# Gating rows straight from x with the affine folded into the weights, one-hot rows by small operations, and eleven dense units in the first stage

### What is the reference?

```python
x_norm = (x - m) * rsqrt(v + LN_EPS) * g_in + b_in          # rows of x
logits = x_norm @ Wn + bn
y_soft = softmax(logits + gumbel(u))
hard = one_hot(argmax(y_soft), 2)
gate = (hard + y_soft - y_soft)[:, 1]                        # 0 or 1 per node
view2 = (adj * gate[:, None] * gate[None, :]) @ x_norm
fusion_gate = sigmoid(concat([x_norm, view2]) @ Wg + bg)
fused = fusion_gate * (x_norm @ W1 + b1) + (1 - fusion_gate) * (view2 @ W2 + b2)
out0 = layernorm(fused + x, g_out, b_out)
```

### What was edited?

ScalarE forms the gated row from x itself, with gate\*rstd as scale and gate\*(-mean\*rstd) as bias, for 127 columns; column 127 holds the gate. The two GpSimd passes over every row go. Since a normalized row sums to zero, a 128x128 matrix FOLD (g_in on the diagonal, minus its last element in the last row, b_in in the last column) multiplied once into the weights of view2 gives the same products. The one-hot rows are made by twelve operations on single tiles per chunk, from bf16 counters, in place of four with broadcast operands. The dense units begin at step 4 in place of 7, and eleven in place of eight lie in the loop. The order of stores, of the gates and of some later units is moved with it.

```diff
-GATE_ORDER = (0, 1, 3, 4, 2, 5, 6, 7, 8, 9, 10, 11)
+GATE_ORDER = (0, 3, 4, 1, 2, 5, 6, 7, 8, 9, 10, 11)
...
-OWN_AFTER = 2
+OWN_AFTER = {7: 3, 12: 4}
 LOOP = 24
-LAG = 7
-DENSE_BEFORE = 8
+LAG = 4
+DENSE_BEFORE = 11
...
-PAIR_UNITS = (5, 4, 5, 4, 5, 4, 5, 4)
+PAIR_UNITS = (5, 4, 5, 4, 4, 5, 5, 4)
...
-GATE_AFTER = 3
+GATE_AFTER = (3, 2, 2, 2, 2, 3)
...
             for n in range(3, RING):
                 load_a(n)
-            for k in range(1, 6):
+            for n in range(RING, NCH):
+                store_gated(n - 5)
+                load_a(n)
+            for k in range(NCH - 5, NCH):
                 store_gated(k)
-            load_a(6)
-            for n in range(7, NCH):
-                store_gated(n - 1)
-                load_a(n)
-            store_gated(NCH - 1)
...
-            def affine_pre(k):
-                tiles = slice(k * BLK, (k + 1) * BLK)
-                pool.wait_ge(S["pre_y"], BLK * (k + 1))
-                if k == 0:
-                    pool.wait_ge(S["norm_rows"], 32)
-                g.tensor_tensor(PICK[:, tiles, :], v4(YB[k % YS][:, :]), b4(GINR[:, :]), ALU.mult).then_inc(S["rows_read"], 1)
-                pool.wait_ge(S["rows_read"], k + 1)
-                g.tensor_tensor(PICK[:, tiles, :], PICK[:, tiles, :], b4(BINR[:, :]), ALU.add).then_inc(S["rows"], 1)
...
-                    if kind == "selected" and n == IN_GROUP[f][-4] and m % 2 == 0:
+                    if kind == "selected" and n == IN_GROUP[f][-8 if f == WIDE else -4] and m % 2 == 0:
...
             def gated(k):
                 act.wait_ge(S["gates"], k // 2 + 1)
-                act.wait_ge(S["rows"], k + 1)
                 for t in range(BLK):
-                    cell = PICK[:, k * BLK + t, :]
-                    a.activation(cell, cell, ACT.Copy, scale=GATE[:, k * BLK + t:k * BLK + t + 1]).then_inc(S["xgf"], 1)
+                    at = k * BLK + t
+                    a.activation(PICK[:, at, 0:P - 1], xin(k)[:, t * P:t * P + P - 1], ACT.Identity,
+                                 bias=GSHIFT[:, at:at + 1], scale=GSCALE[:, at:at + 1]).then_inc(S["xgf"], 1)
...
-                v.tensor_tensor(gate, top, lg[:, :, 1], ALU.subtract).then_inc(S["gates"], 1)
+                link(v.tensor_tensor(gate, top, lg[:, :, 1], ALU.subtract))
+                v.tensor_tensor(GSCALE[:, pair_cols(j)], gate, RSP[:, pair_cols(j)], ALU.mult)
+                v.tensor_copy(PICK[:, pair_cols(j), P - 1], gate)
+                v.tensor_tensor(GSHIFT[:, pair_cols(j)], gate, NMP[:, pair_cols(j)], ALU.mult).then_inc(S["gates"], 1)
...
-                link(v.tensor_tensor(eq, TILES[:, :].rearrange("p (o a) -> p o a", o=1).to_broadcast([P, BLK, NB]),
-                                     tile.rearrange("p (b o) -> p b o", o=1).to_broadcast([P, BLK, NB]), ALU.is_equal))
-                v.tensor_tensor(HOT[:, k % 2, :, :], SLOTS[:, :].rearrange("p (o s) -> p o s", o=1).to_broadcast([P, BLK, P]),
-                                slot.rearrange("p (b o) -> p b o", o=1).to_broadcast([P, BLK, P]), ALU.is_equal)
-                v.tensor_tensor(EQT[:, k % 2, :, :], eq, BASE[:, gate_cols(k)].rearrange("p (b o) -> p b o", o=1).to_broadcast([P, BLK, NB]),
-                                ALU.mult)
-                v.tensor_scalar(EQP[:, k % 2, :, :], eq, LANE[:, 0:1], None, ALU.mult).then_inc(S["eq"], 1)
+                for t in range(BLK):
+                    at = k % 2 * BLK + t
+                    tile, slot = TILE[:, k // 2 % 2, at:at + 1], INSIDE[:, k // 2 % 2, at:at + 1]
+                    v.tensor_scalar(HOT[:, k % 2, t, :], SLOTS[:, :], slot, None, ALU.is_equal)
+                    v.tensor_scalar(EQT[:, k % 2, t, :], TILES[:, :], tile, float(P * (k * BLK + t + 1)), ALU.is_equal, ALU.mult)
+                    last = v.tensor_scalar(EQP[:, k % 2, t, :], TILES[:, :], tile, LANE[:, 0:1], ALU.is_equal, ALU.mult)
+                last.then_inc(S["eq"], 1)
...
             pe.wait_ge(S["weights"], 16 * 5)
+            pe.wait_ge(S["fold"], 4)
+            p.matmul(PS[:, 6, 0:2 * P], FOLD[:, :], RS[:, :], start=True, stop=True)
             p.transpose(PS[:, 4, 0:P], WH, ident)
```

More of the change, by code:

```diff
@@ L125, in work @@
             own = [("own", c, 2 * q + i) for i in (0, 1)]
-            mine = mine[:OWN_AFTER] + own + mine[OWN_AFTER:]
+            after = OWN_AFTER.get(c, 2)
+            mine = mine[:after] + own + mine[after:]
         wait = TAIL_OWN if c > 14 else 0
@@ L158, in build @@
     GATED = {f: i + 1 for i, f in enumerate(GATE_ORDER)}
-    BEFORE_GROUP = {g: 4 if g == WIDE + 1 else GATED[GROUPS[g - 1][0]] if len(GROUPS[g]) == 1 else GATED[GROUPS[g - 1][-1]]
+    BEFORE_GROUP = {g: GATED[4] if g == WIDE + 1 else GATED[GROUPS[g - 1][0]] if len(GROUPS[g]) == 1 else GATED[GROUPS[g - 1][-1]]
                     for g in range(WIDE + 1, len(GROUPS))}
@@ L181, in build @@
         with (nc.sbuf_tensor("PICK", [P, NB, P], F32) as PICK, nc.sbuf_tensor("XALL", [P, N], F32) as XALL,
-              nc.sbuf_tensor("HOT", [P, 2, BLK, P], BF16) as HOT, nc.sbuf_tensor("EQ", [P, 2, BLK, NB], BF16) as EQ,
+              nc.sbuf_tensor("HOT", [P, 2, BLK, P], BF16) as HOT,
               nc.sbuf_tensor("EQT", [P, 2, BLK, NB], BF16) as EQT, nc.sbuf_tensor("EQP", [P, 2, BLK, NB], BF16) as EQP,
-              nc.sbuf_tensor("SLOTS", [P, P], F32) as SLOTS, nc.sbuf_tensor("TILES", [P, NB], F32) as TILES,
-              nc.sbuf_tensor("BASE", [P, NB], BF16) as BASE, nc.sbuf_tensor("LANE", [P, 1], F32) as LANE,
-              nc.sbuf_tensor("GINR", [P, P], F32) as GINR, nc.sbuf_tensor("BINR", [P, P], F32) as BINR):
+              nc.sbuf_tensor("SLOTS", [P, P], BF16) as SLOTS, nc.sbuf_tensor("TILES", [P, NB], BF16) as TILES,
+              nc.sbuf_tensor("LANE", [P, 1], F32) as LANE, nc.sbuf_tensor("FOLD", [P, P], F32) as FOLD):
             pass
@@ L257, in build @@
         VP = sb("VP", [P, 3, BLK])
-        RSP = sb("RSP", [P, 3, BLK])
-        NMP = sb("NMP", [P, 3, BLK])
+        RSP = sb("RSP", [P, NB])
+        NMP = sb("NMP", [P, NB])
+        GSCALE = sb("GSCALE", [P, NB])
+        GSHIFT = sb("GSHIFT", [P, NB])
         MV1 = sb("MV1", [P, BLK, 2])
@@ L286, in build @@
                 *(f"{kind}{slot}" for kind in ("ld", "pick") for slot in range(RING)), "hi", "lo", "used",
-                "xin0", "xin1", "xin2", "xin3", "xin4", "urow", "norm_vecs", "norm_rows", "weights", "vecs", "const", "ident_ready",
+                "xin0", "xin1", "xin2", "xin3", "xin4", "urow", "norm_vecs", "fold", "weights", "vecs", "const", "ident_ready",
                 "numbers", "hard", "rank", "slots", "eq", "numbered", "xg_stored", "count_ready", "nodes",
@@ L291, in build @@
                 "gate_arg", "gate_exp", "gates", "xgf", "xgh", "xgl", "gate_tr", "gate_rows", "gate_stored", *(f"gb_in{i}" for i in range(4)),
-                *(f"xnt_stored{i}" for i in range(XNTS)), "rows", "rows_read", "epi_in",
+                *(f"xnt_stored{i}" for i in range(XNTS)), "epi_in",
                 "hb_sq", "hb_norm", "hb_tanh", "hb_ready", "y2_ready", "rm_psum", "rm_ready", "bias_ready", "resid",
@@ L505, in _ @@
             sp.dma_start(IW[:, P:P + 2], wn).then_inc(S["norm_vecs"], 16)
-            for t, v in ((GINR, g_in), (BINR, b_in)):
-                sp.dma_start(t[:, :], v.partition_broadcast(P)).then_inc(S["norm_rows"], 16)
             load_x(2)
@@ L564, in _ @@
             g.iota(TILES[:, :], [[1, NB]], base=0, channel_multiplier=0, allow_small_or_imprecise_dtypes=True)
-            g.iota(BASE[:, :], [[P, NB]], base=P, channel_multiplier=0, allow_small_or_imprecise_dtypes=True)
             g.iota(LANE[:, :], [[0, 1]], base=0, channel_multiplier=1, allow_small_or_imprecise_dtypes=True).then_inc(S["numbers"], 1)
+            g.memset(FOLD[:, :], 0.0).then_inc(S["fold"], 1)
             g.memset(NHALF[:, :], -0.5)
@@ L578, in rstd_pre @@
                 pool.wait_ge(S["pre_v"], k + 1)
-                wait_n(pool, "pre_y", BLK * (k - 2))
                 pool.nop(nofuse=True)
-                g.tensor_tensor(RSP[:, k % 3, :], VP[:, k % 3, :], NHALF[:, 0:BLK], ALU.pow).then_inc(S["pre_rs"], 1)
-            def affine_pre(k):
-                tiles = slice(k * BLK, (k + 1) * BLK)
-                pool.wait_ge(S["pre_y"], BLK * (k + 1))
-                if k == 0:
-                    pool.wait_ge(S["norm_rows"], 32)
-                g.tensor_tensor(PICK[:, tiles, :], v4(YB[k % YS][:, :]), b4(GINR[:, :]), ALU.mult).then_inc(S["rows_read"], 1)
-                pool.wait_ge(S["rows_read"], k + 1)
-                g.tensor_tensor(PICK[:, tiles, :], PICK[:, tiles, :], b4(BINR[:, :]), ALU.add).then_inc(S["rows"], 1)
-            for k in range(3):
-                rstd_pre(k)
-            affine_pre(0)
-            rstd_pre(3)
+                g.tensor_tensor(RSP[:, gate_cols(k)], VP[:, k % 3, :], NHALF[:, 0:BLK], ALU.pow).then_inc(S["pre_rs"], 1)
+            for k in range(4):
+                rstd_pre(k)
+            pool.wait_ge(S["fold"], 1)
```

(33 more changed lines are left out.)

### What did one profiled run look like?

How to read it: one execution, slowest core, us unless ns; L and a number is a source line. 1 busy time by engine, 2 the same in 40 slices (tenths; PEclk the granted TensorE clock), 3 DMA queues, 4 the chain that set the end, 5 groups by cost and what they waited for, 6 DMA issues and landing times.

```text
span 573.2 us, 6353 instructions; the slowest of 8 cores (559.3 to 573.2 us)
## 1 busy us (share of the span) xinstructions
PE 452.9 (79%) x1721; PEld 297.6 (52%) x1721; DVE 391.6 (68%) x1297; ACT 296.8 (52%) x626; POOL 309.0 (54%) x278
## 2 busy tenths in 40 slices
PE   6555879978989846886988999989999298956770
PEld 2354544425657632664756666666675276544530
DVE  2799996014758950669887979879895837767645
ACT  3555632004646630365856577566765337275623
POOL 3755750577743271584585478567876834414102
PEclk9555699988999886899899999999999598977695
DMA  7489288689999987476998489968996545183000
GB/s 165 146 302 331 86 283 262 197 241 314 338 329 339 308 216 232 158 195 202 308 256 317 116 307 272 359 202 255 305 316 221 172 128 165 44 324 110 2 0 28
DMA packets 40348, 126.81 MB, mean 221 GB/s; under 512 B 5233, under 2 KB 13730, under 8 KB 35442
## 3 DMA queue, kind: packets, MB, share of 16 engines
q0 software_dynamic: 17344, 73.74, 39.5%
q1 hardware_dynamic: 20738, 48.75, 27.5%
q10 hardware_dynamic: 2224, 3.83, 1.8%
HBM read 119.07 MB, written 7.23 MB: 220 GB/s over the span
## 4 chain that ended last, share of the span: by engine, by line
DVE 36%; PE 28%; DMA 13%; POOL 8%; ACT 7%; issue 6%; SPq 1%; ACTq 0%; DVEq 0%; POOLq 0%
DMA A<-in_wide_dram,NODE 9%; DVE AL L1010 8%; PE PS L1318 7%; POOL A L618 5%; PE PS L1355 4%; DVE BS L921 4%; PE PS L1348 3%; DMA SPARE<-in_panels_dram,NODE 2%; ACT AH L795 2%; PE PS L1276 2%; PE PS L1403 2%; PE PS L1404 2%; DMA XALL<-in_x_dram 2%; PE PS L1278 2%; PE PS L1280 2%
## 5 line engine op out<-in xcount | busy, mean ns | idle before, releaser
L1010 DVE TENSOR_TENSOR AL<-A,AH 128x1024 fp32r<-128x1024 f32 x108 | 130.6, 1237 | 38.5 <-ACT AH L795 37.9
L795 ACT ACTIVATE AH<-A 128x1024 fp32r<-128x1024 f32 x108 | 109.4, 1047 | 58.3 <-DMA A<-in_wide_dram,NODE 39.0
L618 POOL DMA_INDIRECT A<-in_panels_dram,NODE x72 | 88.0, 1222 | 35.6 <-issue 18.2
L1276 PE MATMUL PS<-AH,XGH 128*128 128x512 f32 x216 | 78.8, 439 | 35.4 <-DVE AL L1010 19.3
L1278 PE MATMUL PS<-AL,XGH 128*128 128x512 f32 x216 | 72.7, 411 | 0.0
L1280 PE MATMUL PS<-AH,XGL 128*128 128x512 f32 x216 | 71.5, 405 | 0.0
L678 POOL TENSOR_TENSOR r_rs<-r_v,NHALF 128x4 f32<-128x4 f32 x24 | 30.9, 1289 | 74.9 <-DVE r_v L927 74.8
L1276 PEld LDWEIGHTS PS<-AH,XGH 128*128 128x128 f32 x216 | 38.9, 194 | 62.0 <-DVE AL L1010 36.7
L1318 PE MATMUL PS<-A,XT 128*128 128x384 f32 x192 | 67.4, 500 | 1.4 <-DVE XT L1164 1.4
L1348 PE MATMUL PS<-A,XGF 128*128 128x512 f32 x96 | 46.9, 624 | 4.1 <-DMA A<-in_wide_dram,NODE 3.1
L1318 PEld LDWEIGHTS PS<-A,XT 128*128 128x128 f32 x192 | 37.0, 197 | 24.5 <-issue 4.2
(11 more groups left out here) (236 smaller groups left out, 814.9 us busy)
## 6 DMA issues: line engine op xcount, KB each, us to landing
A<-in_near_dram SPq DMA_DIRECT2D x24, 768.0 KB, 7.6
A<-in_dense_dram SPq DMA_DIRECT2D x12, 1024.0 KB, 8.5
xg_scratch<-PICK SPq DMA_DIRECT2D x12, 256.0 KB
GB<-gate_scratch SPq DMA_DIRECT2D x12, 256.0 KB, 6.3
XNT<-xnt_scratch SPq DMA_DIRECT2D x12, 256.0 KB, 3.7
XR<-in_x_dram SPq DMA_DIRECT2D x12, 256.0 KB, 4.7
XALL<-in_x_dram SPq DMA_DIRECT2D x2, 1024.0 KB, 14.6
A<-in_panels_dram,NODE POOLq DMA_INDIRECT x72, 6.6
```

The source lines that it names most:

```text
L618: return pool.indirect_dma_start(out=out, out_offset=None, in_=source, in_offset=rows, element_offset=offset)
L795: a.activation(high(m), loaded(m), ACT.Copy).then_inc(S["hi"], 1)
L1010: v.tensor_tensor(low(m), loaded(m), high(m).bitcast(F32), ALU.subtract).then_inc(S["lo"], 1)
L1276: p.matmul(acc, hi, high(m)[:, cols], start=start, stop=False)
```

### What were the times without the change?

| what | value |
|---|---|
| median of 3 runs | 573.52 us |
| profiled execution, own time | 574.96 us |
| its span (slowest core, core 0) | 573.2 us |
| spans of all cores | 559.3 to 573.2 us |
| busy: PE, DVE, ACT, POOL | 452.9, 391.6, 296.8, 309.0 us |
| DMA | 126.81 MB, mean 221 GB/s |
| chain that ended last, 0 to 200 us: DMA of wide adjacency | 26.7% |
| the same: dense matmuls (L1355) | 12.2% |

### Faster or slower?

New time over old: 0.9671, so faster.

The kernel after takes 555.51 us, median of 4 runs (553.05 to 557.61), against 574.0 us (573.2 to 576.06) for the kernel before beside it: ratio 0.9671, 95% interval 0.9612 to 0.973. The profiled execution of after took 557.61 us; its slowest core, core 3, spans 555.9 us, the others 535.2 to 551.0. Which core is slowest changes from run to run, so the stages are compared by means over the eight cores of one profile each. The times are read from the timelines: the start of the last operation that makes the list of nodes, the end of the last dense matmul, the issue of the first gathered row and of the second wide tile, the start of the gating of chunk 0's product and of the wide group's, and the end.

What follows compares the result with a forecast made beforehand. The prediction took VectorE, slowed by GpSimd, to bound the first stage, then TensorE, with DMA limiting the wide tiles. The wide phase starting 16 us earlier, all counted through to the end, gave 557.5 us, range 550 to 566.

Steps and rivals of the forecast that it cites:

- VectorE is slowed by GpSimd's passes and gains about 15 us: First 190 us: one-hot operation takes 1.77 us beside the passes, 0.69 without; removal frees some 4 us per 13 us step pair.
- TensorE then becomes the limit, last dense matmul at 94 to 100 us against 117: First stage, from 38 us: twelve dense units of 3.5 us, 42 us, plus 14 to 20 us of small products.
- The list before is done at about 91 us with seven dense units still to come: First stage of the kernel before: node list ready near 91 us, then seven dense units near 3.5 us each, to 117.
- Earlier dense units and free buffers bring the wide tiles forward, and this counts: Start of the gather: stores end earlier, buffers are free, four wide tiles go out near 95 us; wide phase 16 us earlier.
- 25 MB at 335 GB/s are 75 us, so their start sets their end: Wide phase: the wide tiles run at the DMA limit, and the rest of the kernel follows in order.
- All of the earlier start counts through to the end: From the wide phase to the kernel's end: the whole 16 us of earlier start is counted as gain.
- Twelve small one-hot operations cost what the four undisturbed ones do: VectorE's first-stage steps: twelve small operations claimed to cost about the same as the four without GpSimd's passes beside them.
- The way to a slower kernel (586 us), a clock that stays at its lower level: First stage: dense units take 7 us, list near 130 us, 13 us after 117; slower given 0.06.

### Why was the prediction right?

**The main cause.** Most of the 18.5 us gained (574.0 to 555.51) comes from the two passes of GpSimd over every chunk of rows, which no longer run beside VectorE in the first stage. Put back into the kernel after, with a result that nobody reads, they took 12 us of it away again: 567.5 us, with the list of selected nodes at 102.5 us in place of 83.8 and the end at 562.3 in place of 545.3 (means of the cores). In the mean over cores and runs they took 18.4 us (545.0 to 563.4). For the slowest core it is less, as the cores of a run lie 14.4 to 21.9 us apart in the kernel after and 2.6 to 4.5 with the passes put back. The other 6.5 us were not found in one place; the order of the later work is a likely part of them (see below). VectorE's cast of eight elements took 1270 ns beside them and 179 ns without, and VectorE set the pace of the first stage: with the passes put back it was busy for 19.00 of 20 us between 40 and 60 us.

- **VectorE is slowed by GpSimd's passes and gains about 15 us: right.** On core 0 the one-hot rows of the eighth of twelve steps end at 83.3 us before and at 68.8 after, 14.5 us earlier, and those of the last at 95.1 and 83.2, 11.8 us earlier. The page "SBUF — State Buffer" of the Trainium skill, section "Who interferes with whom", says that the two engines share a pair of ports, that the instruction which gets it first holds it to its end, and that VectorE operations with two inputs in SBUF contend for it with a GpSimd instruction that reads SBUF, and casts and operations with a scalar in those modes that use the second port. The trace agrees: the stretched operations last about one pass (1270 and 1243 against 1267 ns), the statistics stay at 279 ns.
- **TensorE then becomes the limit, last dense matmul at 94 to 100 us against 117: right in the main.** It ends at 94.1 us on core 0, from which the forecast was read, and at 91.5 in the mean. On the slowest core TensorE is busy for 20.00 of 20 us between 40 and 60 us, at a clock of 0.90; on core 0 before it was 11.33 at 0.50. On every core the list comes 47 to 48 us after the start of the first dense unit. On the slowest core the gather waited for the last stored row, 3.3 us beyond the list.
- **The list before is done at about 91 us with seven dense units still to come: misread.** The tenth of VectorE's twelve steps ended there, and two of the seven units stand ahead of the last numbering: the list was done at 99.4 us on that core. After the change it came not near 95 us but at 83.8 in the mean (80.0 to 87.2).
- **Earlier dense units and free buffers bring the wide tiles forward, and this counts: this step failed for the time.** The second wide tile does go out at 89.3 us in place of 115.9 (means of the cores), but that bought almost nothing on the slowest core. With the dense units moved alone the kernel before took 570.8 us (ratio 0.9965); with them moved back alone the kernel after took 554.2, the same as 555.5. In the mean over cores and runs they are worth 3.5 and 4.0 us (567.2 to 563.7, 549.0 to 545.0), which the wider spread of the cores takes away from the slowest. In the first case the list came no sooner, at 98.8 us: VectorE's steps kept their pace up to 82 us, and four dense units stood ahead of the last numbering. In both pairs the earlier wide tiles go out ahead of the rows of x that the first product needs: chunk 0 is gated 25 us after the first gathered row in place of 15, and in the kernel after TensorE stands idle there for 13.3 to 19.1 us in place of 1.0 to 2.0. A kernel that sent some small loads ahead of the wide tiles cut the 25 us to 22 and ran at 549.1 us; that the order in which GpSimd issues its gathers alone is to blame was read from the trace and not tried.
- **25 MB at 335 GB/s are 75 us, so their start sets their end: the size was wrong, the conclusion held.** From the first gathered row to the gating of the wide group are 119.4 us before and 117.2 after. The DMA engines are full in only a part of it: on core 0 before, their share is 0.62 to 0.71 from 103 to 123 us, 0.98 to 1.00 from there to 200 us, and 0.78 to the end of the group. But its length changed by only 2.2 us, so its start did set its end.
- **All of the earlier start counts through to the end: right.** 16 us were forecast; the first row goes out 18.0 us earlier and the cores end 19.9 us earlier in the mean. From the gating of the wide group to the end are 342.5 us before and 342.8 after. The 16 us were reckoned from the end of the last dense matmul, which moved by 24.0 us in the mean and does not set the time (with the dense units put back it ended 9.9 us later at the same time); that they lie near the 18.0 us is in part luck. The rest, some 2 us, lies inside the wide group. With the later order put back as before, the kernel took 559.4 us and the wide group 119.5 us, so this order is the likely source; its size stayed open.
- **Twelve small one-hot operations cost what the four undisturbed ones do: nearly.** They take 2.0 us a chunk against 1.5 us. With the four put back the kernel took 554.6 us: a gain from this part of the change does not show. Beside the passes the small operations seem to suffer more than the four: with the passes put back the list came at 102.5 us, in the kernel before with the dense units moved, which keeps the four, at 98.8 (these two differ in more than that).
- **The way to a slower kernel (586 us), a clock that stays at its lower level, did not come:** on the slowest core the first dense unit took 5.96 us and the next ones 3.52.

### What carries over to other kernels?

Where two engines run side by side, look at their smallest operations: one that takes as long as a whole operation of the other is waiting for it, whatever the dependencies say, and taking the other's work away pays at once if the slowed engine sets the pace. A dense matmul or a load that ends ten microseconds earlier may be worth nothing to the slowest core; look which wait ends last behind it. When larger transfers are issued sooner, look at what they now overtake: a small one that the next product needs may be better issued first (the run with some small loads ahead points that way). Where only the slowest core counts, look at the spread of the cores too: a change can help the average core and not the slowest.

### What did the runs show of the hardware that was not expected?

- A GpSimd pass that nobody depends on stretched a VectorE cast of eight elements per partition from 179 to 1270 ns and a subtraction of the same size from 167 to 1243 ns, and left the statistics of 128 elements at 279 ns. So the width does not decide: the operation of eight elements was held up and that of 128 was not.
- In the kernel before with the dense units moved, TensorE had a clock of 0.79 and was busy for 19.89 of 20 us between 40 and 60 us (core 6), against 0.50 and 11.33 before (core 0), and the list came no sooner (98.8 against 97.9 us in the mean): VectorE still fed the numbering at its old pace up to 82 us, and more of TensorE's own units stood ahead of the list.
- Behind the wide group all eight kernels took 341.9 to 343.7 us in the mean of the cores, whatever had been moved ahead of it.
